# Group 0's maxima: four pairs become eight plain passes; the empty queries' memsets, W_proj's norm, the key rows and the first loads are moved

## The edit

Four of group 0's eight pairs, those of query tile 2, become eight plain maxima, so that 28 plain ones come ahead of four pairs and four last ones; the first 20 still run between the projections. The last four matmuls that sum W_proj's norm, and its total, move behind group 0's maxima, in places where filler matmuls stood. The constant rows of the keys are written in two parts. The first two chunks come in two transfers each instead of four, in runs of 2 KB from inputs whose rows are laid out by partition. On GpSimd the memsets of the empty queries move behind the third chunk's inverse deviation and the low part of W_v; on ScalarE the high part of W_k moves ahead of the first split.

```diff
@@ -72,11 +72,12 @@
 TURN_AT = 2
 
 
-FIRST = 20
-PAIRS = [(h, s, 1, 2) for s in (2, 3) for h in range(HPG)]
+SINGLE = [b for b in range(NBANK) if BANKS[b][1] == 0 or BANKS[b][0] < 3]
+FIRST = len(SINGLE)
+PAIRS = [(h, 3, 1, 2) for h in range(HPG)]
 LATE = [("pair", i) for i in range(len(PAIRS))] + [b for b in range(NBANK) if BANKS[b][:2] == (3, 3)]
 NFIRST = FIRST + len(LATE)
-STREAM = [(0, b) for b in range(FIRST)] + [(0, b) for b in LATE]
+STREAM = [(0, b) for b in SINGLE] + [(0, b) for b in LATE]
 for _g in range(1, NG):
     for _b in range(NBANK):
         STREAM.append((_g, _b))
@@ -90,20 +91,20 @@
 AHEAD = 8
 WARM, WARM_WAIT = 18, 4
 
-FILL = (NFIRST - 3, *range(NFIRST - 1, NFIRST + 1 + AHEAD))
+FILL = (NFIRST - 3, NFIRST - 1, NFIRST, *range(NFIRST + 5, NFIRST + 1 + AHEAD))
 PROLOGUE = NFIRST + 1 + AHEAD
 
 EARLY = {3: (5, 5), 4: (5, 5)}
 MAX0 = sum(map(sum, EARLY.values()))
-assert MAX0 == FIRST
+assert MAX0 <= FIRST
 
 
 
 
 BACK = [(0, k, cols) for k in range(KC) for cols in ((0, CH), (CH, 3 * D))] + [(1, g, (0, D)) for g in range(NG)]
-BACK_AT = dict(zip((15, 16, 17, 18, 28, 29, 30, 31), range(len(BACK))))
-SUM_AT = {21: 0, 36: 1}
-SCALE_AT = 30
+BACK_AT = dict(zip((15, 16, 17, 18, *range(NFIRST + 1, NFIRST + 5)), range(len(BACK))))
+SUM_AT = {21: 0, NFIRST + 7: 1}
+SCALE_AT = NFIRST - 2
 
 
 
@@ -239,7 +240,7 @@
 
 F_HIGH_NEXT = 8
 HALF_HIGH_AT = LAST1 + 3
-HALF_OUT_AT = {LAST0 - 1: 0, LAST0: 1, LAST1 + 3: 2, LAST1 + 6: 3}
+HALF_OUT_AT = {LAST1 - 2: 0, LAST1: 1, LAST1 + 3: 2, LAST1 + 6: 3}
 
 LN0_STD, LN0_TR, LN0_HIGH = LAST1 + 7, LAST1 + 11, LAST1 + 11
 
@@ -455,7 +456,7 @@
         pd = [bank[6], bank[7]]
 
         s_x = [sem(f"s_x{n}") for n in range(NSEQ)]
-        s_xt = [[sem(f"s_x{n}_{t}") for t in range(TPC)] for n in range(SPREAD)]
+        s_xt = [[sem(f"s_x{n}_{h}") for h in range(2)] for n in range(SPREAD)]
         s_xnd = sem("s_xnd")
         s_u, s_sigma, s_live, s_ffnc, s_bias, s_row, s_krow = (
             sem(n) for n in ("s_u", "s_sigma", "s_live", "s_ffnc", "s_bias", "s_row", "s_krow"))
@@ -520,10 +521,8 @@
 
         @block.sync
         def _(sp):
-            xk_v = xk_in.rearrange("(c t p) d -> c p t d", t=TPC, p=P)
-
             def load_x(n):
-                sp.dma_start(xs[xs_of[n]][:, :, :], xk_v[SEQ[n]]).then_inc(s_x[n], 16)
+                sp.dma_start(xs[xs_of[n]][:, :, :], xk_in[SEQ[n]]).then_inc(s_x[n], 16)
 
             wq_v = wqkv_in.rearrange("(k p) n -> p k n", p=P)
 
@@ -531,11 +530,9 @@
                 cols = slice(n * D, (n + 1) * D)
                 sp.dma_start(wq[:, :, cols], wq_v[:, :, cols]).then_inc(s_w[n], 16)
 
-            for t in range(BY_DVE):
-                sp.dma_start(x[:, t, :], xq_in[t * P:(t + 1) * P, :]).then_inc(s_xt[0][t], 16)
+            sp.dma_start(x[:, 0:BY_DVE, :], xq_in[:, 0:BY_DVE, :]).then_inc(s_xt[0][0], 16)
             load_w(0)
-            for t in range(BY_DVE):
-                sp.dma_start(xs[xs_of[1]][:, t, :], xk_in[t * P:(t + 1) * P, :]).then_inc(s_xt[1][t], 16)
+            sp.dma_start(xs[xs_of[1]][:, 0:BY_DVE, :], xk_in[0, :, 0:BY_DVE, :]).then_inc(s_xt[1][0], 16)
             load_w(1)
             load_w(2)
             load_x(2)
@@ -715,9 +712,9 @@
             projection_low(0, s_wlo)
             inverse_std(1)
             projection_low(1, s_wlo)
-            empty_queries(0)
             inverse_std(2)
             projection_low(2, s_wlo_v)
+            empty_queries(0)
 
             pool.wait_ge(s_tr, QSEQ + 1)
             pool.memset(vt[:, :, 0:H * VW].rearrange("p j (h w) -> p j h w", w=VW)[:, :, :, HD:VW], 1.0).then_inc(s_vones, 1)
@@ -874,24 +871,25 @@
                 cols = slice(n * D, (n + 1) * D)
                 act.activation(wq_hi[:, :, cols], wq[:, :, cols], ACT.Copy).then_inc(s_whi, 1)
 
-            for t in range(BY_DVE, TPC):
-                act.dma_start(x[:, t, :], xq_in[t * P:(t + 1) * P, :]).then_inc(s_xt[0][t], 16)
-            for t in range(BY_DVE, TPC):
-                act.dma_start(xs[xs_of[1]][:, t, :], xk_in[t * P:(t + 1) * P, :]).then_inc(s_xt[1][t], 16)
+            act.dma_start(x[:, BY_DVE:, :], xq_in[:, BY_DVE:, :]).then_inc(s_xt[0][1], 16)
+            act.dma_start(xs[xs_of[1]][:, BY_DVE:, :], xk_in[0, :, BY_DVE:, :]).then_inc(s_xt[1][1], 16)
             act.dma_start(row_s, krow_in).then_inc(s_row, 16)
             act.dma_start(live[:, :], live_in[:, None]).then_inc(s_live, 16)
             act.dma_start(sp_in[:, 0:1], sqkv_in[None, :].to_broadcast([P, 1])).then_inc(s_sigma, 16)
             act.dma_start(sp_in[:, 1:2], sproj_in[None, :].to_broadcast([P, 1])).then_inc(s_sigma, 16)
             projection_high(0)
             normalise(0)
+            projection_high(1)
             split_high(0)
-            projection_high(1)
             normalise(1)
             projection_high(2)
 
+            def key_rows(i, pairs):
+                act.dma_start(kp[PROW + i:PROW + i + 1, pairs, :].bitcast(f32),
+                              row_s[i:i + 1, None, :].to_broadcast([1, pairs.stop - pairs.start, N])).then_inc(s_krow, 16)
+
             act.wait_ge(s_row, 16)
-            for i in range(2):
-                act.dma_start(kp[PROW + i:PROW + i + 1, :, :].bitcast(f32), row_s[i:i + 1, None, :].to_broadcast([1, NPAIR, N])).then_inc(s_krow, 16)
+            key_rows(0, slice(0, HPG // 2))
             for n in range(NSEQ):
                 for m in range(KC):
                     act.wait_ge(s_k, n * KC + m + 1)
@@ -910,6 +908,8 @@
                     if n >= 1 and SEQ[n - 1] != "q":
                         values_out(SEQ[n - 1], m)
                 if n == NSEQ - 2:
+                    key_rows(0, slice(HPG // 2, NPAIR))
+                    key_rows(1, slice(0, NPAIR))
                     sig_sums()
             act.wait_ge(s_ql[0], 2 * len(Q_PARTS) * 16)
             act.wait_ge(s_tr, NSEQ)
@@ -922,12 +922,11 @@
                 act.activation(above[i % 2][:, :], pair_ps[i % 2], ACT.Relu).then_inc(s_ab, 1)
 
             sum_squares(0)
+            values_out(KCH - 1, 0)
+            sums_copy(0)
+            values_out(KCH - 1, 1)
             for i in range(len(PAIRS)):
                 difference_above(i)
-                if i == 2:
-                    sums_copy(0)
-                if i in (2, 5):
-                    values_out(KCH - 1, i // 3)
 
             def transposed_max(i):
                 g = STREAM[i][0]
@@ -945,8 +944,8 @@
                 act.wait_ge(s_am, NG + half)
                 act.activation(ah[NG - 1][:, cols], rdb[:, cols], ACT.Copy).then_inc(s_ah, 1)
 
+            transposed_max(STREAM.index((0, "turn")))
             sum_squares(1)
-            transposed_max(STREAM.index((0, "turn")))
             sums_copy(1)
 
             act.wait_ge(s_scale, 1)
@@ -1168,6 +1167,8 @@
                 s, c, h = BANKS[b]
                 if b == 0:
                     pe.wait_ge(s_ql[g], 2 * len(Q_PARTS) * 16)
+                if b == 0 and g == 1:
+                    pe.wait_ge(s_krow, 3 * 16)
                 if g == 0:
                     pe.wait_ge(s_kl[c], KEYS_IN[c] * 16)
                 elif b == 0:
@@ -1264,7 +1265,7 @@
                         project_values(SEQ[n - 1], m)
                     if n in EARLY:
                         if taken == 0:
-                            pe.wait_ge(s_krow, 2 * 16)
+                            pe.wait_ge(s_krow, 16)
                         for i in range(taken, taken + EARLY[n][m]):
                             max_and_norm(i)
                         taken += EARLY[n][m]
@@ -1429,8 +1430,8 @@
                 if SPREAD <= n < NSEQ:
                     dve.wait_ge(s_x[n], 16)
                 for t, s in enumerate(tiles):
-                    if n < SPREAD:
-                        dve.wait_ge(s_xt[n][t], 16)
+                    if n < SPREAD and t % BY_DVE == 0:
+                        dve.wait_ge(s_xt[n][t // BY_DVE], 16)
                     i = dve.bn_stats(stats[:, n, t, :], s)
                 i.then_inc(s_stats, 1)
                 dve.wait_ge(s_stats, n + 1)
@@ -1844,7 +1845,9 @@
         krow[0, :late] = NEG
         live = np.ones(P, np.float32)
         live[:late] = 0.0
-        own = [xk, np.ascontiguousarray(x[b, r::CPB]), krow, live]
+        xk = xk.reshape(KCH, TPC, P, D).transpose(0, 2, 1, 3)
+        xq = x[b, r::CPB].reshape(QT, P, D).transpose(1, 0, 2)
+        own = [np.ascontiguousarray(xk), np.ascontiguousarray(xq), krow, live]
         feeds.append(dict(zip(_KINDS, own + shared)))
     nc = bacc.Bacc("TRN2", target_bir_lowering=False, dynamic_dma_scratch_size=1024, num_devices=CORES)
     args = [nc.dram_tensor(name, feeds[0][name].shape, mybir.dt.from_np(feeds[0][name].dtype), kind="ExternalInput").ap()
```

## What the kernel has to compute

```python
x = batch                                   # (2, 2048, 256), 16 heads of 16
x = x + attn(layernorm(x))                  # causal; W_qkv and W_proj scaled by sigma_param / sigma
x = x + moe(layernorm(x))                   # 8 experts (all computed, 2 gated per token) and a shared one
x = x + gate_layer(layernorm(x))
x = x + moe(layernorm(x))

def sn_dense(x, W, u, sigma_param):
    v = W @ u;    v = v / norm(v)
    u2 = W.T @ v; u2 = u2 / norm(u2)
    sigma = einsum('c,cd,d->', v, W, u2)
    return x @ (sigma_param[0] / sigma * W)

qkv = sn_dense(layernorm(x), W_qkv, u_qkv, sigma_qkv)
att = softmax(where(causal, (q @ k.T) * hd ** -0.5, -max), axis=-1)
```

## Baseline

| | us |
|---|---|
| time, median of 3 runs | 393.25 |
| the profiled execution's own time | 395.24 |
| its span on the slowest core (core 7) | 393.5 |
| spans of the eight cores | 386.8 to 393.5 |
| PE / DVE / ACT / POOL busy on core 7 | 373.6 / 273.3 / 221.2 / 153.4 |

### Its profile

One profiled execution on the slowest core, in us unless ns is written; L12 is line 12 of the kernel. 1 busy time (PEld: TensorE's weight loads), 2 busy tenths in 40 slices (PEclk: granted clock), 3 DMA queues, 4 the chain that ended last, 5 costly groups with the idle time before them and its releaser, 6 DMA issues.

```text
span 393.5 us, 7559 instructions; the slowest of 8 cores (386.8 to 393.5 us)
## 1 busy us (share of the span) xinstructions
PE 373.6 (95%) x2809; PEld 303.0 (77%) x2809; DVE 273.3 (69%) x652; ACT 221.2 (56%) x397; POOL 153.4 (39%) x226
## 2 busy tenths in 40 slices
PE   6699999999899999898999999999999999999996
PEld 6467656455555565465588999999999999999996
DVE  3986765998798898735338877686956679475443
ACT  2476545287587777766857744546445463553331
POOL 5674242334414533631258590131432404322231
PEclk9999999999999999988999999999999999999999
DMA  7888678099611002040072000000000000000000
GB/s 197 188 193 237 191 214 161 8 229 214 131 30 73 4 1 83 2 162 2 2 249 89 2 0 2 2 0 2 1 2 2 2 0 2 1 14 16 0 2 27
DMA packets 14170, 26.89 MB, mean 68 GB/s; under 512 B 3259, under 2 KB 7718, under 8 KB 13734
## 3 DMA queue, kind: packets, MB, share of 16 engines
q1 hardware_dynamic: 12934, 25.71, 24.9%
q10 hardware_dynamic: 1200, 0.71, 0.9%
HBM read 20.19 MB, written 5.78 MB: 66 GB/s over the span
## 4 chain that ended last, share of the span: by engine, by line
PE 70%; DVE 15%; ACT 7%; issue 4%; DMA 2%; POOL 1%; ACTq 0%; DVEq 0%; SPq 0%
PE ps L1056 8%; PE ps L1057 8%; PE ps L1058 8%; PE bank L1177 8%; PE bank L1221 6%; PE bank L1056 5%; PE bank L1057 5%; PE bank L1058 5%; DVE part L1503 4%; PE ps L1197 4%; PE ps L1200 3%; PE bank L1224 2%; ACT pr L962 1%; DVE hf L1754 1%; PE ps L1123 1%
## 5 line engine op out<-in xcount | busy, mean ns | idle before, releaser
L1056 PE MATMUL ps<-xtf,whi 128*128 128x256 f32 x320 | 91.2, 285 | 1.3 <-DVE hf L1754 1.3
L1057 PE MATMUL ps<-xtf,whi 128*128 128x256 f32 x320 | 90.5, 283 | 0.0
L1058 PE MATMUL ps<-xtf,w_lo 128*128 128x256 f32 x320 | 90.5, 283 | 0.0
L811 POOL TENSOR_TENSOR hh<-hf,hh 128x512 fp32r<-128x512 f32 x30 | 39.4, 1314 | 105.8 <-ACT hh L1032 105.8
L1032 ACT ACTIVATE hh<-hf 128x512 fp32r<-128x512 f32 x40 | 25.3, 632 | 66.7 <-DVE hf L1754 66.6
L1056 PEld LDWEIGHTS ps<-xtf,whi 128*128 128x128 f32 x320 | 61.1, 191 | 2.1 <-POOL w_lo L696 1.0
L1177 PE MATMUL bank<-kp,qp 97*128 97x512 f32 x144 | 59.5, 439 | 2.2 <-DVE part L1503 1.1
L1057 PEld LDWEIGHTS ps<-xtf,whi 128*128 128x128 f32 x320 | 61.1, 191 | 0.0
L1058 PEld LDWEIGHTS ps<-xtf,w_lo 128*128 128x128 f32 x320 | 61.1, 191 | 0.0
L1503 DVE TENSOR_REDUCE part<-bank 128x1 f32<-128x512 f32 x84 | 53.2, 684 | 7.7 <-PE bank L1177 7.4
L1754 DVE SCALAR_TENSOR_TENSOR hf<-ps,b,sil 128x256 f32<-128x256 f32 x80 | 35.0, 478 | 33.7 <-PE ps L1058 20.6
(11 more groups left out here) (226 smaller groups left out, 711.8 us busy)
## 6 DMA issues: line engine op xcount, KB each, us to landing
w_raw<-wffn_in SPq DMA_DIRECT2D x10, 768.0 KB, 7.0
k_split<-kst SPq DMA_DIRECT2D x8, 512.0 KB, 5.0
kp<-k_split SPq DMA_DIRECT2D x6, 512.0 KB, 17.0
xs<-xk_in SPq DMA_DIRECT2D x3, 512.0 KB, 9.0
qp<-q_split SPq DMA_DIRECT2D x24, 64.0 KB, 4.0
kp<-k_split SPq DMA_DIRECT2D x12, 128.0 KB, 3.8
kp<-k_split SPq DMA_DIRECT2D x3, 384.0 KB, 7.0
q_split<-kst SPq DMA_DIRECT2D x2, 512.0 KB, 6.0
```

The costliest lines, as they stand in the source:

```text
L811: pool.tensor_tensor(hh[u % HRING][1][:, :, :], hf[u % 2][:, :, :], hh[u % HRING][0][:, :, :].bitcast(f32), ALU.subtract).then_inc(s_hlo, 1)
L1056: pe.matmul(out_ap, lh, rh, start=start, stop=False)
L1057: pe.matmul(out_ap, lh, rl, start=False, stop=False)
L1058: return pe.matmul(out_ap, ll, rh, start=False, stop=stop)
```

## Measured

New time over old: 1.0084, so slower.

The changed kernel takes 397.0 us (median of six runs, 395.85 to 404.48), the kernel before 393.31 us (six runs). The ratio is 1.0084, with a 95% interval of 1.0058 to 1.0110: 0.84% slower.

The account below looks back on a forecast made before the run. Two stretches were taken to count, the start and the end of group 0's maxima, with TensorE busy nearly throughout behind them. 1.8 + 0.5 - 0.8 + 1.4 = 2.9 us, 3.5 with core 7's stall: 389.7 us, between 387.3 and 392.4.

Parts of the forecast that it names:

- 2.9 to 3.5 us of gain: Start and group 0's maxima together: 2.9 us for an ordinary slowest core, 3.5 us where core 7's stall counts.
- The start: First chunks, VectorE and GpSimd: moving the memsets takes 1.8 us off core 6's chain, up to about 4 off core 7's.
- the 0.8 us: Start: the moved memsets stay as long and meet the next chunk's small operations, giving back 0.8 us.
- the 0.5 us that I expected of the loads: Start: loading the first chunks in runs twice as long saves perhaps 0.5 us.
- nothing waits for them: Split key rows, and W_proj's sums: they move work that nothing waits for; no cost was counted.
- the shorter waits: End of group 0's maxima: about half of VectorE's 5.1 us wait goes, and plain maxima start 1.5 us earlier.
- the extra passes: Group 0's maxima: four more VectorE passes of about 0.61 us, masked ones a little more, cost 2.6 us.
- 1.4 us: End of group 0's maxima: net gain from shorter waits and earlier plain maxima, less four more VectorE passes.
- That a shift reaches the end: Behind the start and group 0's maxima TensorE is busy nearly throughout, so a shift should reach the end.
- The way to a slower end that I named: Extra passes find VectorE full, memsets stall the fourth chunk's statistics by 3.6 us: near 394.5 us; chance of slower 0.07.

## Afterwards

### Why the prediction was wrong

I forecast 389.7 us, from 2.9 to 3.5 us of gain at the start and in group 0's maxima. The time was 397.0 us, 3.3 to 3.7 us slower than before. The extra passes over the maxima did not do this: with that part of the change alone the kernel took 393.27 us (ratio 0.9981, 0.9952 to 1.0011). What did it came along with it. The largest cause that a run shows by itself is the move of two memsets on GpSimd, which alone took the kernel before to 395.03 us (ratio 1.0053, 1.0028 to 1.0078). Next comes the move of two quarters of the output projection: without it the changed kernel took 395.39 us, 1.0035 times the kernel before instead of 1.0084.

**The start: the gain was right, what is given back was not.** I said that VectorE and GpSimd hold each other up, that moving the memsets frees about 2 us, and that 0.8 us comes back when they meet the next chunk's small operations. The gain came, 2.2 us at the third chunk's split on the median core. Then the next two chunks lost 3.8 us, and the 0.8 us is the step that failed. I looked for a new meeting of VectorE with the memsets themselves; that one cost only 0.1 us, in a 128x4 operation of 0.30 us. What I mis-sized is the order behind the memsets. The fourth chunk's inverse deviation now stands in GpSimd's queue behind 3.6 us of memsets: on all eight cores GpSimd takes it up 2.9 us after VectorE has done its input, where it had been 0.1 to 0.2. TensorE idles 2.30 us for it on every core, where it had not idled, and its granted clock then drops to the lower level for 3.4 us, which makes the way from the fourth chunk's transposes to the fifth's split 9.1 to 9.8 us instead of 8.1 to 8.5. The fifth chunk's split is 1.7 us late, by one execution of each kernel. Part of that can be chance: in three kernels with an unchanged start it came at 33.9 to 34.8 us, in five with the memsets moved at 34.9 to 36.1. The memsets' move alone shows the same wait of 2.9 us and the same idle 2.30 us on all eight cores.

A second new meeting looks worse and costs little. Behind the inverse deviation GpSimd starts a product of 3.44 us, and VectorE runs into it with the fifth chunk's means: 3.37 us for an operation that takes 0.17. The Trainium skill, in "SBUF — State Buffer", section "SBUF: two separate sides", says that VectorE's two-port operations and GpSimd share one pair of ports by an exclusive lock, which whichever starts first holds for its whole instruction. By that rule the trace agrees: the product began 0.10 us ahead, and VectorE's operation ended with it, at 29.31 and 29.28 us. But no core's chain of waits goes through it. Where an operation was held 3.4 us and the clock stayed full, on two cores of the kernel with the quarters put back, the way to the fifth split took 8.4 us, at most 0.3 more than before.

To put the memsets back in the changed kernel brings nothing, 397.0 us. Its normalisations of the second chunk meet the memsets on all eight cores, where they then last 3.1 to 4.7 us; on core 7 they last 1.3 with the memsets moved. The changed loads and ScalarE's changed order are what is left to bring them there; neither was run alone, so the 0.5 us that I expected of the loads is not tested.

**The key rows: "nothing waits for them".** Nothing waits for the rows, but their issue stands in ScalarE's queue. Two issues take 1.66 us in front of the norm's sums, and the next keys' eviction is 1.22 us late. TensorE idles 1.3 us instead of 0.3 for it, and six of eight cores then had 3.4 us at the lower clock. With the key rows written as before, the rest of the change kept, the idle time and the low pieces there were gone and the first exponential of the median core came 2.4 us earlier; the kernel took 395.41 us (ratio 1.0063, 1.0041 to 1.0086, against 1.0084, 1.0058 to 1.0110 with them), a gain in time that the intervals do not separate. On top of the projection's quarters put back (below, 1.0035), key rows put back gave 1.0028, again within the noise.

**The output projection: not in the prediction at all.** The diff also moves two quarters of it by seven and eight steps, which I passed over. On four of eight cores in the profiled execution the clock stayed at its lower level for 6.8 to 10.2 us, in the kernel before for 3.4 at a time. With the quarters put back the kernel took 395.39 us and had no such piece; with their move alone, the kernel before took 394.75 us (ratio 1.0029, 0.9995 to 1.0062) and had them on four cores. On a core that keeps its clock TensorE is busy 3.15 instead of 3.68 of the 4 us where these pieces lie; that this is how the move lengthens them is likely, not shown. The Trainium skill, in "TensorE: Matmul & The Clock Gate", section "What's actually happening", has two levels, 1.2 and 2.4 GHz, set by how busy the engine has been. By that rule the rows agree: inside a piece the granted clock is 0.50, outside 1.00, and on core 7 it falls behind 5 us with TensorE busy 3.83. Core 0 had 3.82 in the same window and kept its clock.

**The maxima: the gain came, and was spent.** I counted the shorter waits and the extra passes and came to 1.4 us. VectorE's wait did fall from 5.1 to 0.3 us, and the last maximum of group 0 came 1.1 us nearer to the last keys. But I took W_proj's late sums to be free. They stand among passes that VectorE can do every 0.65 us, and TensorE needs 0.95 for a sum and a bank: 0.85 us go back. 0.3 us are left.

**That a shift reaches the end** was right, and so the losses reached it too: 3.2 us at the first exponential of the median core, 3.3 in the ratio. The way to a slower end that I named came half true. The memsets did stall the fourth chunk's statistics, by 2.9 us of their 3.6; the passes that find VectorE full did not cost the rest, and its 394.5 us was 2.5 us short.

The parts do not add up exactly, as the time is that of the slowest core and the clock's long pieces fall on some cores only. One thing is open. With memsets and key rows both as before the kernel took 400.57 us (ratio 1.0196, 1.0150 to 1.0242), with one or two cores at a clock of 0.957 to 0.965 in every run. I have shown where this time is, at the lower clock from 137 us on, and not why that combination has it.

### What to carry to other kernels

When work is moved down an engine's queue, read what stands behind it there: the operations that now wait are the cost, not the moved work. Where two engines hold each other up, a gain that sets one of them ahead moves the collision to the next long instruction of the other; then look whether anything waits for the held one, as a long stall beside the chain costs little. An idle gap of TensorE can cost twice, by itself and by the clock behind it. And price every hunk of a diff by itself, small ones too: an issue in ScalarE's queue, or matmuls taken out of a stretch where TensorE is not fully busy.

### What the runs showed of the hardware that was not expected

- A VectorE operation on 128x4 elements was held for 3.36 to 3.39 us by a GpSimd product of 3.44, while four statistics operations on 128x256 elements beside a memset kept their 1.39 us (core 7, from 19.53 us on). Only some of VectorE's operations are held.
- Behind 2.30 us of idle TensorE at the fourth chunk the granted clock was at its lower level for 3.4 us on all eight cores of the changed kernel, on seven with the memsets' move alone and on six with the quarters put back. Behind 1.27 to 1.35 us of it, at the last keys, six of eight cores of the changed kernel had such a piece and four with the quarters put back; behind 0.32 us at the same place, in the kernel before, none.
- With two quarters of the output projection moved away from it, a piece at the lower clock became two to three times as long, on four cores of eight. Such a piece costs about a third of its length: with one of 10.2 us core 7 of the changed kernel needs 315.0 us from the first exponential to the end, core 0 without one 311.5.
